# Causal attention: expert outputs added two batches ahead, the norm spread over six steps, its root by Newton's method on VectorE

## Chip, cores, metric

One core of a Trainium2 chip. The time is what the device takes for one execution of the whole program, in microseconds; the median of several runs counts. The kernel is one program of six layers; only the fifth, the causal attention, is touched.

## The reference

Six layers run over x of 4 batches of 1024 tokens with 128 channels. The ones around the change, cut to what matters:

```python
t = t + _L2_ffn_ref(_ln_t(t), ...)     # 8 experts, the best two of each token, weighted by their gates
t = t + _L3_attn_ref(_ln_t(t), W_attn, W_proj)

def _ln_t(v, eps=1e-05):
    m = mean(v, -1); s = var(v, -1)
    return (v - m) / sqrt(s + eps)

def _L3_attn_ref(x, W_attn, W_proj):   # 4 heads of 32 channels
    q, k, v = split(x @ W_attn, 3)
    att = einsum('bhqd,bhkd->bhqk', q, k) / sqrt(32)
    att = softmax(where(causal, att, lowest))
    return einsum('bhqk,bhkd->bhqd', att, v) @ W_proj
```

## The kernel before, in words

All five engines have their own instruction stream; semaphores (`wait_ge`, `then_inc`) order them. The function `attention3` (L1813) computes the fifth layer. The residual `resid` stays in SBUF as 128 partitions x 8 tiles (m) x 4 batches x 128 channels. The experts' outputs of the layer before lie in DRAM; the last step of that layer, the gated sum of two rows per token, is done here.

*Per batch.* GpSimd's `gather(b)` (L1984) fetches sixteen blocks of rows with indirect DMAs into one of two buffers `y_in`; gathers 2 and 3 wait until the buffer's earlier contents have been added. VectorE adds them to the residual in 16 instructions (`combine`, L2144, 128x128 each), counts mean and variance (`stats`, `aggregate`, L2156 to L2171), ScalarE takes the inverse root of the variance as Exp(-0.5 Ln) (`root`, L2281), VectorE forms the shift (L2176), and the eight tiles are normalized, four by VectorE (tiles 0, 1, 4, 5, L2180) and four by ScalarE (L2293). TensorE turns each half of them (`turn_x`, L2019, L2023), ScalarE copies a half from PSUM as the high part of a split (`take_x_high`, L2298), VectorE subtracts it to get the low part (`take_x_low`, L2185). TensorE then projects six pieces of q, k and v (three matmuls each, L88 to L90); ScalarE and VectorE split them again (L2278, L2207) or copy v (L2211). q and k pass through DRAM (SyncE, L1942, then loads L1930, L1934).

*Softmax steps.* A batch has 32 steps (8 query tiles x 4 heads), with widths growing from 128 to 1024 keys. Step n: scores on TensorE (L2049, causal mask L2051), the negated row maximum on VectorE (`largest`, L2216), the exponential on ScalarE (L2307), and, two steps later, transposes (L2065), copied to SBUF by VectorE (L2222) or ScalarE (L2313). Every four steps come the reciprocal of the sums (L2226, L2230), its transpose (L2091, L2319) and the output tile (L2078, L2235). After the last step the output projection (L2116) is added to the residual in two halves (L2256), and the next batch turns v (L2031) once the first half has been added.

*The order of work* is written out by hand: each engine has a `batch` function whose loop over n interleaves the steps of batch b with the preparation of batch b+1:

```python
def norm_step(b, parity, n):        # VectorE, at step n of batch b-1
    if n == 0: take_weight(b)
    if n < 4:    combine(b, parity, n // 2, n % 2)
    elif n == 4: stats(b, 0); stats(b, 1)
    elif n == 5: aggregate(b)
    elif n == 7: shift_of(b); normalize(b)
```

ScalarE has `root(b + 1)` at n = 6 and its tiles at n = 7; TensorE turns half 0 at n = 8 and half 1 at n = 12, the two copies follow at n = 9 and 13, the projections at n = 16, 20, ... 36. Batch 0 is prepared ahead of the loop; batch 3 prepares nothing. TensorE and ScalarE run batches 0 to 2 in a hardware loop (`Fori`) and batch 3 behind it; VectorE's four batches are written out. ScalarE's table loads (ACT_TABLE_LOAD) are placed automatically in front of a function whose table may not be the one loaded.

*GpSimd's queue*: gathers 0, 1, 2, the first three weight pieces of the next layer split (`split_loaded`, L155 to L161), gather 3, and then per batch a copy of k (L2005) and, for batches 1 and 2, three more pieces. *SyncE's queue*: stores and loads of q and k, with three weight loads (L153) behind each of the first three batches; a weight load waits for the split of the piece two before it, as there are two staging buffers.

*Layout.* `x_place` and `x_source` (L1856, L1857) give the order in which the turned rows are walked: SBUF holds them as (h w), 32 x 32, a PSUM bank as (w h), 16 x 32. Both are walked w first, so that a run of 32 columns of PSUM is written at a stride of 32 columns.

In the first attention layer, ScalarE's loop also enters with another table than it leaves with (L634), and a stream transpose on VectorE (L531) reads PSUM at a stride of 128 columns:

```python
cols = ps[:].rearrange("p j (c b h) -> p b h (j c)", c=4, b=B)
v.transpose(y[:, b * N:(b + 1) * N].rearrange("p (h w) -> p h w", h=H), cols[:, b])
```

Of the kernel before, what the change touches and what calls it, by code (L numbers as in the profile page):

```python
# [21 lines left out]
P = 128  # L22
# [20 lines left out]
class Program:  # L43
# [27 lines left out]
    def sb(self, name, shape, dt=F32, ctx=None):  # L71
        return (ctx or self.ctx).enter_context(self.nc.sbuf_tensor(name, shape, dt))
# [1740 lines left out]
def attention3(k):  # L1813
# [9 lines left out]
    with ExitStack() as ctx:  # L1823
# [22 lines left out]
        parts = sb("f_parts", [P, M, 6])  # L1846
        shift, twice, apart, squares, mean, ln_inv = (
            sb("f_" + n, [P, M]) for n in ("shift", "twice", "apart", "squares", "mean", "ln_inv"))
        xh, xT = sb("f_xh", [P, M, C]), Split(k, "f_xT", [P, N], ctx)
# [3 lines left out]
                                      "normed_dve", "x_turned", "x_high", "x_low"))  # L1853
        AGREE, BY_DVE, HALF = 6, (0, 1, 4, 5), M // 2
        BY_ACT = tuple(m for m in range(M) if m not in BY_DVE)
        x_place = lambda t, half: t[:].rearrange("c (h w) -> c w h", w=W)[:, 16 * half:16 * half + 16]  # L1856
        x_source = lambda bank: bank.rearrange("c (w h) -> c w h", h=H)  # L1857
        early_bank = lambda half: ps[:, 4 + half]
# [61 lines left out]
        with nc.Block() as block:  # L1920
# [60 lines left out]
            def _(pool):  # L1981
# [14 lines left out]
                pool.wait_ge(combined, 2 * M)  # L1996
                gather(2)
                weights.split_loaded(pool, g, some_weights(0))
                for b in range(1, B):
                    if b == 1:  # L2000
                        pool.wait_ge(combined, 4 * M)
                        gather(3)
                    pool.wait_ge(k_loaded, b * 64 + 64)
                    pool.wait_ge(s_ready, b * STEPS)
                    g.tensor_copy(qk[1][:, :, 0:512], next_k).then_inc(k_copied, 1)  # L2005
                    if b < 3:
                        weights.split_loaded(pool, g, some_weights(b))

            @block.tensor
            def _(pe):  # L2010
# [8 lines left out]
                def turn_x(b, half, into):  # L2019
                    pe.wait_ge(normed_act, b * HALF + HALF // 2 * half + HALF // 2)  # L2020
                    pe.wait_ge(normed_dve, b * HALF + HALF // 2 * half + HALF // 2)
                    for m in range(HALF):
                        mm = t.transpose(into[:, m * P:m * P + P], xh[:, half * HALF + m], k.ident[:])  # L2023
                    mm.then_inc(x_turned, 1)
# [108 lines left out]
            def _(dve):  # L2133
# [27 lines left out]
                def aggregate(b):  # L2161
# [8 lines left out]
                    v.tensor_tensor(squares[:], squares[:], apart[:], ALU.add).then_inc(agreed, 1)  # L2170
                    v.tensor_scalar(mean[:], twice[:], 0.5, None, ALU.mult).then_inc(agreed, 1)  # L2171

                def shift_of(b):
                    dve.wait_ge(agreed, b * AGREE + AGREE)
                    dve.wait_ge(rooted, b * 2 + 2)
                    v.scalar_tensor_tensor(shift[:], mean[:], -1.0, ln_inv[:], ALU.mult, ALU.mult).then_inc(inverted, 1)  # L2176
# [10 lines left out]

                def norm_step(b, parity, n):
                    if n == 0:
                        take_weight(b)  # L2190
                    if n < 4:
                        combine(b, parity, n // 2, n % 2)
                    elif n == 4:
                        stats(b, 0)
                        stats(b, 1)
                    elif n == 5:
                        aggregate(b)
                    elif n == 7:
                        shift_of(b)
                        normalize(b)  # L2200
# [11 lines left out]

                def batch(b, parity, last):
                    def largest(n):
# [23 lines left out]
                    for n in range(STEPS + OUT_LAG + 1):  # L2238
# [6 lines left out]
                        if n < STEPS:  # L2245
                            largest(n)
                        if n < 8 and not last:
                            norm_step(b + 1, parity, n)
                        if 0 <= n - LAG < STEPS:
# [7 lines left out]

                for n in range(8):
                    norm_step(0, 0, n)
                for half in range(2):  # L2260
                    take_x_low(0, half, early_bank(half))
                for p in range(PIECES):
                    low(0, p, early_area(p))
                for b in range(B):
                    batch(b, (b + 1) % 2, b == B - 1)

            @block.scalar
            def _(act):
                s = nc.scalar

                def high(b, p, of):
                    w, i = pieces[p]
                    if w < 2:
                        act.wait_ge(proj_ready, b * PIECES + p + 1)
                        if not isinstance(b, int):
# [3 lines left out]
                                     scale=1.0 if w else SCALE).then_inc(hi_taken, 1)  # L2279

                def root(b):  # L2281

                    act.wait_ge(agreed, b * AGREE + 5)
                    s.activation(ln_inv[:], squares[:], ACT.Ln, bias=1e-5, scale=1.0 / C).then_inc(rooted, 1)
                    act.wait_ge(rooted, b * 2 + 1)
                    s.activation(ln_inv[:], ln_inv[:], ACT.Exp, scale=-0.5).then_inc(rooted, 1)

# [12 lines left out]
                def batch(b, last):  # L2300
# [20 lines left out]
                    for n in range(STEPS + OUT_LAG):  # L2321
# [11 lines left out]
                        if n == 6 and not last:  # L2333
                            root(b + 1)
                        if n == 7 and not last:
                            normalize(b + 1)
                        if n >= TAKE_INV and (n - TAKE_INV) % 4 == 0:
                            take_inv((n - TAKE_INV) // 4)

                root(0)  # L2340
                normalize(0)
# [112 lines left out]
```

## Time and profile before

| what | us |
|---|---|
| median of 3 runs | 1163.58 |
| lowest, highest | 1159.95, 1165.12 |
| the profiled execution, its own time | 1162.47 |
| its span, first to last instruction | 1160.7 |
| TensorE, VectorE, ScalarE, GpSimd busy | 892.4, 785.0, 602.3, 244.8 |
| TensorE's mean granted clock | 0.877 of full |

Times in the rows are microseconds from the start of the span, unless marked ns. A row of a timeline gives start, duration, engine, line of the kernel, operation, what it writes and reads, and how many instructions it merges; in brackets stands how long the engine was idle before it and what ended that. PE is TensorE's matmul, PEld its weight load, DVE VectorE, ACT ScalarE, POOL GpSimd, SP SyncE, and a small q behind a name the queue that issues DMAs. Successive instructions of an engine overlap a little, so that a row of several can be shorter than their sum. In a row of windows, (x16) counts the instructions.

### The profile page before, as it was taken

How to read it: one execution, taken by the hardware profiler on the slowest of the kernel's cores; microseconds unless marked ns; L12 is line 12 of the kernel's file. 1: busy time of each engine (PE TensorE's matmuls, PEld its weight loads, DVE VectorE, ACT ScalarE, POOL GpSimd, SP SyncE). 2: the span in 40 equal slices, each digit the busy share in tenths (PEclk: the TensorE clock that was granted, in tenths of full speed). 3: DMA queues.
4: the chain of work that ended last, by engine and by line, in shares of the span. 5: the costliest groups of instructions: out<-in, count | busy, mean ns of one | idle time of the engine just before them, and what ended most of it. 6: DMA issues, size and time to landing. Idle time of an engine off the chain costs nothing. (4 is left out here: it accounts for less than half of the span.)

```text
span 1160.7 us, 20306 instructions
## 1 busy us (share of the span) xinstructions
PE 892.4 (77%) x6569; PEld 707.1 (61%) x6570; DVE 785.0 (68%) x1831; ACT 602.3 (52%) x1281; POOL 244.8 (21%) x254
## 2 busy tenths in 40 slices
PE   3599999965365389999613795885889678999998
PEld 3377877844253289999512563563566456777775
DVE  3466666696656756666434676767868755888887
ACT  0044344344424545555322763755758566888885
POOL 1494000043100164443176611001000000000000
PEclk8799999978576589999856796997999888999999
DMA  9703000000001145566219453360430005353330
GB/s 383 292 7 115 3 0 1 1 1 0 1 1 73 33 134 151 151 150 149 70 53 238 104 156 69 91 143 10 127 91 2 1 7 144 99 131 88 90 81 19
DMA packets 57466, 100.42 MB, mean 87 GB/s; under 512 B 7731, under 2 KB 29251, under 8 KB 55993
## 3 DMA queue, kind: packets, MB, share of 16 engines
q1 hardware_dynamic: 52856, 90.30, 26.6%
q0 software_dynamic: 4544, 9.32, 3.4%
q8 instruction: 33, 0.54, 0.2%
q14 instruction: 33, 0.26, 0.1%
HBM read 81.76 MB, written 17.83 MB: 86 GB/s over the span
## 5 line engine op out<-in xcount | busy, mean ns | idle before, releaser
L2307 ACT ACTIVATE f_prob<-psum,f_neg_max 128x128 f32<-128x128 f32 (+7 forms) x128 | 95.1, 743 | 80.7 <-DVE f_neg_max L2216 79.5
L2216 DVE TENSOR_REDUCE f_neg_max<-psum 128x1 f32<-128x128 f32 (+7 forms) x128 | 96.0, 751 | 27.5 <-PE psum L2051 26.6
L2065 PE MATMUL psum<-ident,f_prob 128*128 128x128 f32 x576 | 92.8, 290 | 28.1 <-DVE f_probT L2222 15.9
L1788 DVE TENSOR_TENSOR e_weighted_lo<-e_weighted,e_weighted_hi 128x512 fp32r<-128x512 f32 x128 | 88.5, 691 | 24.5 <-ACT e_weighted_hi L1722 18.6
L1716 ACT ACTIVATE e_hid<-psum,f_b 128x512 f32<-128x512 f32 x128 | 87.5, 690 | 32.6 <-PE psum L90 30.7
L1401 POOL DMA_INDIRECT e_x_in<-x_rows,e_gather_from x78 | 76.1, 976 | 108.6 <-PE psum L1423 55.2
L1784 DVE TENSOR_TENSOR e_weighted<-e_hid,e_gate_all 128x512 f32<-128x512 f32 x128 | 87.6, 685 | 9.2 <-DMA e_gate_all<-gate_rows 9.2
L2065 PEld LDWEIGHTS psum<-ident,f_prob 128*128 128x128 f32 x576 | 65.2, 148 | 34.9 <-DVE f_probT L2222 19.6
L2049 PE MATMUL psum<-f_k,f_q 128*128 128x512 f32 (+2 forms) x192 | 72.8, 436 | 14.4 <-DMA f_q<-qk_parts 14.4
L1479 ACT ACTIVATE e_gate<-psum 128x256 f32<-128x256 f32 (+1 forms) x117 | 44.7, 382 | 73.0 <-PE psum L90 73.0
L1722 ACT CAST e_weighted_hi<-e_weighted 128x512 fp32r<-128x512 f32 x128 | 78.4, 613 | 7.2 <-DVE e_weighted L1784 7.2
L1514 DVE TENSOR_TENSOR e_hidT<-e_gate,psum 128x256 f32<-128x256 f32 (+1 forms) x117 | 48.9, 418 | 40.7 <-ACT e_gate L1479 40.3
L88 PE MATMUL psum<-e_x_hi,e_w_now_hi 128*128 128x256 f32 (+1 forms) x234 | 72.8, 311 | 0.0
L1988 POOL DMA_INDIRECT f_y_in<-y_rows,pair_row x64 | 60.4, 944 | 46.3 <-DMA y_rows<-y 27.2
L634 ACT ACTIVATE b_prob<-psum,b_neg_max 128x1024 f32<-128x1024 f32 x32 | 35.7, 1115 | 64.2 <-DVE b_neg_max L573 64.2
L1444 PE MATMUL psum<-w,e_hidT 128*128 (+1 forms) x468 | 62.5, 283 | 5.6 <-DVE e_hidT L1514 2.0
L89 PE MATMUL psum<-e_x_lo,e_w_now_hi 128*128 128x256 f32 (+1 forms) x234 | 66.5, 284 | 0.0
L90 PE MATMUL psum<-e_x_hi,e_w_now_lo 128*128 128x256 f32 (+1 forms) x234 | 66.2, 283 | 0.0
L1444 PEld LDWEIGHTS psum<-w,e_hidT 128*128 128x128 f32 (+1 forms) x468 | 55.2, 191 | 13.4 <-issue 13.4
L486 PE MATMUL psum<-b_probT,b_val 128*128 128x128 f32 x512 | 62.5, 275 | 0.2 <-ACT b_attT L647 0.2
L486 PEld LDWEIGHTS psum<-b_probT,b_val 128*128 128x128 f32 x512 | 59.9, 192 | 1.8 <-issue 1.8
L2313 ACT COPY f_probT<-psum 128x384 f32<-128x384 f32 (+3 forms) x96 | 44.2, 460 | 29.8 <-PE psum L2065 29.6
(403 smaller groups left out, 2315.5 us busy)
## 6 DMA issues: line engine op xcount, KB each, us to landing
e_gate_all<-gate_rows SPq DMA_DIRECT2D x16, 1024.0 KB, 8.7
e_w_raw<-in_w SPq DMA_DIRECT2D x78, 171.0 KB
conv_xs<-in_x_rows SPq DMA_DIRECT2D x8, 1152.0 KB, 20.2
qk_parts<-y SPq DMA_DIRECT2D x32, 256.0 KB, 2.6
f_q<-qk_parts SPq DMA_DIRECT2D x32, 256.0 KB, 5.0
f_k<-qk_parts SPq DMA_DIRECT2D x20, 256.0 KB, 8.3
y_rows<-y SPq DMA_DIRECT2D x39, 128.0 KB, 1.8
conv_taps<-in_taps SPq DMA_DIRECT2D x8, 512.0 KB, 20.9
```

Source lines behind the costliest of these rows:

```text
L88: t.matmul(out, left[0], right[0], start=first, stop=False)
L486: mm = t.matmul(OUT, val[:, kb], probT[m % 2][:, kb], start=(kb == 0), stop=(kb == 7))
L1401: g.indirect_dma_start(x_in[i % 4][:, half], None, x_rows, bass.IndirectOffsetOnAxis(gather_from[:, at:at + 1], 0)).then_inc(gathered[i % ...
L1444: mm = t.matmul(Y[j % 2][:, half * C:half * C + C], hidT[j % 2][0:n, c, half * P:half * P + P], k.w2[0:n, c, bass.ds(e, 1)].rearrange("p e ...
L1716: s.activation(hid[n % HID][:], ps[:, n % 4], ACT.Gelu, bias=k.f1_b[:, n:n + 1]).then_inc(hid_taken, 1)
L1722: s.copy(w_hi[n % RING], weighted[n % RING][:]).then_inc(hi_ready, 1)
L1784: v.tensor_tensor(weighted[n % RING][:], hid[n % HID][:], gate_all[parity][:, e], ALU.mult).then_inc(multiplied, 1)
L1788: v.tensor_tensor(w_lo[n % RING], weighted[n % RING][:], w_hi[n % RING].bitcast(F32), ALU.subtract).then_inc(lo_ready, 1)
L2049: t.matmul(into, qk[0][:, h, qi * P:qi * P + P], qk[1][:, h, some], start=True, stop=(keys > lo + 512), skip_group_check=True)
L2065: mm = t.transpose(TR[:, place(n, kb)], prob[n % 4][:, kb * P:kb * P + P], k.ident[:])
L2216: v.tensor_reduce(neg_max[:, n:n + 1], sc(n), AX.X, ALU.max, negate=True).then_inc(max_ready, 1)
L2307: s.activation(prob[n % 4][:, 0:(n // HEADS + 1) * P], sc(n), ACT.Exp, bias=neg_max[:, n:n + 1], accum_out=total[:, n:n + 1]).then_inc(pro ...
```

## The change

VectorE adds all of batch 0 and, behind the projections of batch 0, all of batch 1 before the loop; batch b+2 is added in the last steps of batch b (n = 34, 36, 38). The norm's steps move forward: statistics at n = 1 and 2, aggregate at 3, root at 4 and 5, shift and tiles at 6. The root no longer uses ScalarE: VectorE scales the variance, makes a seed by shifting the bits and subtracting from a constant, and runs three rounds of Newton's method of three operations each on 128x8 values. ScalarE normalizes six tiles, at n = 6, VectorE two. GpSimd's fourth gather moves in front of the first weight split. The turned rows are walked h first.

```diff
-        AGREE, BY_DVE, HALF = 6, (0, 1, 4, 5), M // 2
+        AGREE, BY_DVE, HALF = 7, (0, 4), M // 2
+        ROUNDS = 3
+        ROOT = 2 + 3 * ROUNDS
-        x_place = lambda t, half: t[:].rearrange("c (h w) -> c w h", w=W)[:, 16 * half:16 * half + 16]
-        x_source = lambda bank: bank.rearrange("c (w h) -> c w h", h=H)
+        x_place = lambda t, half: t[:].rearrange("c (h w) -> c h w", w=W)[:, :, 16 * half:16 * half + 16]
+        x_source = lambda bank: bank.rearrange("c (w h) -> c h w", h=H)
...
                 gather(2)
+                pool.wait_ge(combined, 4 * M)
+                gather(3)
                 weights.split_loaded(pool, g, some_weights(0))
                 for b in range(1, B):
-                    if b == 1:
-                        pool.wait_ge(combined, 4 * M)
-                        gather(3)
...
-                    pe.wait_ge(normed_act, b * HALF + HALF // 2 * half + HALF // 2)
-                    pe.wait_ge(normed_dve, b * HALF + HALF // 2 * half + HALF // 2)
+                    pe.wait_ge(normed_act, b * len(BY_ACT) + len(BY_ACT) // 2 * (half + 1))
+                    pe.wait_ge(normed_dve, b * len(BY_DVE) + len(BY_DVE) // 2 * (half + 1))
...
+                    dve.wait_ge(agreed, b * AGREE + 5)
+                    v.tensor_scalar(squares[:], squares[:], 1.0 / C, 1e-5, ALU.mult, ALU.add).then_inc(agreed, 1)
+
+                def root(b, rounds):
+
+                    dve.wait_ge(agreed, b * AGREE + AGREE)
+                    if 0 in rounds:
+                        v.tensor_scalar(ln_inv[:].bitcast(U32), squares[:].bitcast(U32), 1, None,
+                                        ALU.logical_shift_right).then_inc(rooted, 1)
+                        dve.wait_ge(rooted, b * ROOT + 1)
+                        v.tensor_scalar(ln_inv[:].bitcast(U32), ln_inv[:].bitcast(U32), -1.0, float(0x5f3759df), ALU.mult,
+                                        ALU.add).then_inc(rooted, 1)
+                    for i in rounds:
+                        steps = b * ROOT + 2 + 3 * i
+                        dve.wait_ge(rooted, steps)
+                        v.tensor_tensor(ln_inv2[:], ln_inv[:], ln_inv[:], ALU.mult).then_inc(rooted, 1)
+                        dve.wait_ge(rooted, steps + 1)
+                        v.scalar_tensor_tensor(ln_inv2[:], ln_inv2[:], -0.5, squares[:], ALU.mult, ALU.mult).then_inc(rooted, 1)
+                        dve.wait_ge(rooted, steps + 2)
+                        v.scalar_tensor_tensor(ln_inv[:], ln_inv2[:], 1.5, ln_inv[:], ALU.add, ALU.mult).then_inc(rooted, 1)
...
-                def norm_step(b, parity, n):
-                    if n == 0:
-                        take_weight(b)
-                    if n < 4:
-                        combine(b, parity, n // 2, n % 2)
+                def combine_all(b):
+                    take_weight(b)
+                    for half in range(2):
+                        for q in range(2):
+                            combine(b, b % 2, half, q)
+
+                def norm_step(b, n):
+                    if n == 1:
+                        stats(b, 0)
+                    elif n == 2:
+                        stats(b, 1)
+                    elif n == 3:
+                        aggregate(b)
                     elif n == 4:
-                        stats(b, 0)
-                        stats(b, 1)
+                        root(b, range(0, 1))
                     elif n == 5:
-                        aggregate(b)
-                    elif n == 7:
+                        root(b, range(1, ROUNDS))
+                    elif n == 6:
                         shift_of(b)
                         normalize(b)
...
+                        if b + 2 < B:
+                            if n == STEPS + 2:
+                                take_weight(b + 2)
+                                combine(b + 2, b % 2, 0, 0)
+                            elif n == STEPS + 4:
+                                combine(b + 2, b % 2, 0, 1)
+                            elif n == STEPS + OUT_LAG:
+                                combine(b + 2, b % 2, 1, 0)
+                                combine(b + 2, b % 2, 1, 1)
...
-                for n in range(8):
-                    norm_step(0, 0, n)
+                combine_all(0)
+                for n in range(7):
+                    norm_step(0, n)
...
                     low(0, p, early_area(p))
+                combine_all(1)
...
-                def root(b):
-
-                    act.wait_ge(agreed, b * AGREE + 5)
-                    s.activation(ln_inv[:], squares[:], ACT.Ln, bias=1e-5, scale=1.0 / C).then_inc(rooted, 1)
-                    act.wait_ge(rooted, b * 2 + 1)
-                    s.activation(ln_inv[:], ln_inv[:], ACT.Exp, scale=-0.5).then_inc(rooted, 1)
...
                         if n == 6 and not last:
-                            root(b + 1)
-                        if n == 7 and not last:
                             normalize(b + 1)
```

## Rows read from the trace of the kernel before

**Rows 1.** Windows, batch 1: length, PE, PEld, DVE, ACT, POOL busy, clock, DMA share, GB/s.

```profile
704.50:783.40 78.90, 59.02 (x570) 40.47 (x570) 58.03 (x128) 46.71 (x111) 7.58 (x7) 0.87 0.36 90
```

**Rows 2.** VectorE's timeline: first and ninth maximum of batches 0, 1, 3 (start, duration).

```profile
628.65 0.29 DVE L2216 TENSOR_REDUCE f_neg_max<-psum 128x1 f32<-128x128 f32 x1 [13.94 <-PE psum L2051]
...
642.76 0.55 DVE L2216 TENSOR_REDUCE f_neg_max<-psum 128x1 f32<-128x384 f32 x1
...
704.55 0.28 DVE L2216 TENSOR_REDUCE f_neg_max<-psum 128x1 f32<-128x128 f32 x1
...
722.93 0.55 DVE L2216 TENSOR_REDUCE f_neg_max<-psum 128x1 f32<-128x384 f32 x1
...
862.21 0.48 DVE L2216 TENSOR_REDUCE f_neg_max<-psum 128x1 f32<-128x128 f32 x2
...
868.76 0.55 DVE L2216 TENSOR_REDUCE f_neg_max<-psum 128x1 f32<-128x384 f32 x1
```

**Rows 3.** Windows of line L2153 in batches 0, 1: length, DVE busy, clock, DMA share, GB/s.

```profile
628.00:643.00 15.00, 4.54 (x16) 0.50 1.00 227
704.50:723.00 18.50, 8.79 (x16) 0.58 0.04 15
```

**Rows 4.** Timeline, one addition beside one subtraction of GpSimd.

```profile
705.63 1.43 DVE L2153 SCALAR_TENSOR_TENSOR resid<-f_y_in,f_weight,resid 128x128 f32<-128x128 f32 x1
705.64 1.26 POOL L161 TENSOR_TENSOR f_lo<-f_stage,f_hi 128x512 fp32r<-128x512 f32 x1
```

**Rows 5.** Timeline of batch 1: root, normalizing, turning (idle time and its end in brackets).

```profile
718.70 1.28 ACT L2284 ACT_TABLE_LOAD   x1
...
721.83 0.17 DVE L2176 SCALAR_TENSOR_TENSOR f_shift<-f_mean,f_ln_inv 128x8 f32<-128x8 f32 x1 [2.74 <-ACT f_ln_inv L2286]
...
722.34 1.64 ACT L2293 ACTIVATE f_xh<-resid,f_shift,f_ln_inv 128x128 f32 x4
...
724.36 1.09 PE L2023 MATMUL psum<-ident,f_xh 128*128 128x128 f32 x4 [4.43 <-ACT f_invT L2319]
```

**Rows 6.** Groups by line and shape: busy us, mean ns | idle before, releaser.

```profile
L2278 ACT ACTIVATE y<-psum 128x512 fp32r<-128x512 f32 x16 | 9.5, 592 | 5.2 <-PE psum L90 4.8
...
L2298 ACT CAST f_xT_hi<-psum 128x512 fp32r<-128x512 f32 x8 | 8.1, 1040 | 2.8 <-PE psum L2023 2.8
...
L2286 ACT ACTIVATE f_ln_inv<-f_ln_inv 128x8 f32<-128x8 f32 x4 | 0.8, 209 | 0.0
...
L2207 DVE SCALAR_TENSOR_TENSOR y<-psum,y 128x512 fp32r<-128x512 f32 x16 | 11.1, 692 | 17.5 <-ACT y L2278 17.5
...
L2185 DVE TENSOR_TENSOR f_xT_lo<-psum,f_xT_hi 128x512 fp32r<-128x512 f32 x8 | 8.7, 1095 | 14.4 <-ACT f_xT_hi L2298 14.4
...
L531 DVE STREAM_TRANSPOSE y<-psum 128x1024 f32<-128x1024 f32 x4 | 4.6, 1218 | 0.8 <-PEq L202 0.8
```

**Rows 7.** VectorE's timeline: two dependent tiny operations.

```profile
716.97 0.15 DVE L2168 SCALAR_TENSOR_TENSOR f_apart<-f_apart 128x8 f32<-128x8 f32 x1
717.16 0.17 DVE L2170 TENSOR_TENSOR f_squares<-f_squares,f_apart 128x8 f32<-128x8 f32 x1
```

**Rows 8.** VectorE's timeline at the end of batch 0.

```profile
700.83 0.69 DVE L2211 COPY f_vT<-psum 128x512 f32<-128x512 f32 x1 [3.00 <-PE psum L90]
...
703.05 0.69 DVE L2256 TENSOR_TENSOR resid<-resid,psum 128x512 f32<-128x512 f32 x1 [1.25 <-PE psum L2116]
```

**Rows 9.** ScalarE's timeline: a load in the first attention; batch 1's first exponential.

```profile
106.67 1.28 ACT L634 ACT_TABLE_LOAD   x1
...
704.87 0.37 ACT L2307 ACTIVATE f_prob<-psum,f_neg_max 128x128 f32<-128x128 f32 x1 [5.69 <-DVE f_neg_max L2216]
```

**Rows 10.** Timelines of GpSimd and SyncE's queue.

```profile
644.20 0.29 POOL L159 CAST gate_hi<-f_stage 128x128 fp32r<-128x128 f32 x1 [10.60 <-DMA f_stage<-in_gate]
...
651.09 0.94 POOL L1988 DMA_INDIRECT f_y_in<-y_rows,pair_row  x1 [0.30 <-issue]
...
661.63 0.80 SPq L1942 DMA_DIRECT2D qk_parts<-y  x2
```

More of the change, by code:

```diff
@@ L1846, in attention3 @@
         parts = sb("f_parts", [P, M, 6])
-        shift, twice, apart, squares, mean, ln_inv = (
-            sb("f_" + n, [P, M]) for n in ("shift", "twice", "apart", "squares", "mean", "ln_inv"))
+        shift, twice, apart, squares, mean, ln_inv, ln_inv2 = (
+            sb("f_" + n, [P, M]) for n in ("shift", "twice", "apart", "squares", "mean", "ln_inv", "ln_inv2"))
         xh, xT = sb("f_xh", [P, M, C]), Split(k, "f_xT", [P, N], ctx)
@@ L2171, in aggregate @@
                     v.tensor_scalar(mean[:], twice[:], 0.5, None, ALU.mult).then_inc(agreed, 1)
+                    dve.wait_ge(agreed, b * AGREE + 5)
[16 more added lines that the diff above has]
+                        v.scalar_tensor_tensor(ln_inv[:], ln_inv2[:], 1.5, ln_inv[:], ALU.add, ALU.mult).then_inc(rooted, 1)
                 def shift_of(b):
                     dve.wait_ge(agreed, b * AGREE + AGREE)
-                    dve.wait_ge(rooted, b * 2 + 2)
+                    dve.wait_ge(rooted, b * ROOT + ROOT)
                     v.scalar_tensor_tensor(shift[:], mean[:], -1.0, ln_inv[:], ALU.mult, ALU.mult).then_inc(inverted, 1)
@@ L2211, in low, with batch @@
                         v.tensor_copy(vT[:, some_of(i)], of).then_inc(proj_taken, 1)
-                def batch(b, parity, last):
+                def batch(b, last):
                     def largest(n):
@@ L2246, in batch @@
                             largest(n)
-                        if n < 8 and not last:
-                            norm_step(b + 1, parity, n)
+                        if not last:
+                            norm_step(b + 1, n)
+                        if b + 2 < B:
[7 more added lines that the diff above has]
+                                combine(b + 2, b % 2, 1, 1)
                         if 0 <= n - LAG < STEPS:
@@ L2263, in _ @@
                     low(0, p, early_area(p))
+                combine_all(1)
                 for b in range(B):
-                    batch(b, (b + 1) % 2, b == B - 1)
+                    batch(b, b == B - 1)
             @block.scalar
@@ L2338, in batch @@
                             take_inv((n - TAKE_INV) // 4)
-                root(0)
                 normalize(0)
```

## The prediction

> **What bounds the kernel now.** One core, four batches of causal attention in a row; only this stage is touched, so I read the busy time per batch first, then VectorE's timeline, and last what it and the others waited for. In a whole batch no engine is full: of 78.9 us TensorE is busy 59, VectorE 58, ScalarE 47 [rows 1]. The bound is a ring per softmax step: scores, row maximum (VectorE), exponential (ScalarE), transposes, copies. Whatever stands in a queue of the ring delays all. From the first maximum of a batch to its ninth, eight short steps take 14.1 us in batch 0, 18.4 us in batch 1 (batch 2 is the same within 0.1) and 6.5 us in batch 3, which prepares no successor [rows 2]. That difference is what the change works on.
>
> It has three parts. (a) Sixteen gated additions stand among the steps: 4.54 us in batch 0 but 8.79 us in batch 1 [rows 3]. The surplus is a clash with GpSimd: an addition of 0.34 us that begins beside GpSimd's 1.26 us subtraction lasts 1.43 us, until that one ends [rows 4]. (b) The root by Ln and Exp costs ScalarE two table loads of 1.28 us and two operations of 0.21 us [rows 5, 6]; VectorE stands still for 2.74 us and TensorE, whose transposes of the normed rows wait for ScalarE's queue, for 4.43 us [rows 5]. (c) Each half of the turned rows is copied by ScalarE in 1.04 us and subtracted by VectorE in 1.10 us, one after the other; the same 512 columns written contiguously take 0.59 and 0.69 us [rows 6].
>
> **The change, part by part.** *Additions moved.* Batch 1's go behind batch 0's projections, where VectorE then waits 13.9 us for the first scores [rows 2]. Sixteen at 0.28 us, the pace of 4.54 / 16, are 4.5 us; their last operands land about 2.5 us after the gather, which has room before those scores. Cost zero; without that cover it would be 4.5 us. Batches 2 and 3 are added at the ends of batches 0 and 1. The first eight (2.3 us, with the weight copy 2.5) fit into the 3.0 us for which VectorE waits before the last value piece. The last eight (2.3 us) stand before the output sums, where only 1.25 us is idle [rows 8]: the first sum is 1.0 us late, but 0.3 us of waiting between the two sums absorbs part (1.50 us from the first sum to the next maximum for two of 0.6 us pace [rows 2, 8]). Next late is the next batch's first maximum, +0.7 us, twice. GpSimd's subtractions run just behind that maximum [rows 4], so the moved additions end before them.
>
> *Root by Newton.* Twelve dependent operations (scaling, two for the seed, nine in three rounds) at the 0.19 us from one dependent tiny operation to the next [rows 7]: 2.3 us, all on VectorE, against 2.98 us on ScalarE and the 2.74 us stall. The two-input ones can meet GpSimd's subtraction.
>
> *Normalizing.* VectorE drops two tiles (some 0.6 us, at the additions' pace), ScalarE gets two more: four take 1.64 us [rows 5], so 0.385 us pace, +0.77 us, begun one step earlier.
>
> *Table loads.* Ln is gone, but the loop is now entered with the table of the previous stage and left with that of Exp, so I expect one load of 1.28 us before the first exponential of each looped batch: the first attention does this, its load running in front of the wait [rows 9]. Here ScalarE idles 5.69 us at that place [rows 9]. Three loads remain of eight, cost zero; uncovered they would be 3.8 us.
>
> *Sum for batch 0,* with S the first maximum. Scores 2 and 3 still come from TensorE, whose value turning and ScalarE's copy of it pace the first steps, so the fourth maximum stays at about S+4.2: here the freed time is idle. Then: aggregate 0.7, maximum 0.33, first round with seed 1.0, copy 0.2, maximum 0.33, two rounds 1.2, reciprocal and spread 0.35, maximum 0.33: about S+8.8. The shift 0.2, ScalarE's exponential 0.5, six tiles 2.3, then copy, exponential and copy 0.85: TensorE's turning starts at S+12.7. The same point was at S+15.5 (in batch 1 724.36 minus 704.55, less the 4.3 us of clashes [rows 2, 3, 5]). Gain 2.8 us.
>
> *Batches 1 and 2.* By the same walk from +0.7, but GpSimd splits weights at their start (rows 4 are 1.1 us behind the first maximum, and the 4.25 us of surplus say that it goes on for several), and now aggregate and Newton's first round meet it. Two waits of at most 1.26 us each are likely: I put 1.8 us. Turning starts at about 718.7 instead of 724.36: gain 5.6 us each, the boundary included; 7.8 without any clash, 3 if nearly every two-input operation waits.
>
> *Layout of the copies.* Writes become runs of 16 columns, reads of PSUM take a stride of 32 columns. The nearest row is the stream transpose of 1024 columns, which reads PSUM at a stride of 128 columns in 1.22 us, 1.19 ns a column against 1.35 for contiguous 0.69 / 512 [rows 6]. I take the contiguous prices: -0.45 us and -0.40 us per half, in series, both halves of each looped batch on the ring: 6 x 0.85 = 5.1 us. Bounds: 0 (the read costs what the write did) and 5.1.
>
> *Before batch 0.* The chain 12 x 0.19 = 2.3 replaces one exposed load and two operations, 1.28 + 0.42 + two handovers = 1.9: +0.4; two more tiles +0.77; copies -0.85: +0.3 us. Bounds -0.4 and +1.3.
>
> *GpSimd and SyncE.* The fourth gather goes in front of the first weight split: its sixteen transfers (0.94 us and a gap of 0.30 each) start at 633.6, where GpSimd waited 10.6 us, and the split moves from 644.2 to about 653.6 [rows 10]. SyncE's third weight load waits for that split; behind it stand the stores of the next batch's pieces, now first issued at 661.6 [rows 10] and by this sum at about 657. Piece 0 is split by 654.4: 2.7 us to spare, cost zero. The late halves of q and k share the DMA with the gather and are needed only at the seventeenth score.
>
> Sum: +0.3 - 2.8 - 2 x 5.6 - 5.1 = -18.8 us. The profiled run took 1162.5 us (span 1160.7), 1.1 below the median of 1163.6; I apply the difference to the median: 1144.8 us.
>
> **Two rules weighed.** The strided PSUM read is priced above by the stream transpose. The Trainium skill (SBUF — State Buffer, Door 1: The DMA port swizzle) says that SBUF has 16-byte lines and PSUM 8-byte ones, and that non-contiguous PSUM access slows matmuls greatly. For the old strided writes the trace agrees (1.04 against 0.59); carried over to reads by ScalarE and VectorE it would speak against this change and makes the slow rival below.
>
> The clash is priced above from rows 4. The Trainium skill (SBUF — State Buffer, Who interferes with whom) calls the pair of ports that both use an exclusive lock held for a whole instruction, taken by VectorE where both inputs lie in SBUF. The trace agrees (1.43 us). By that rule an operation of 0.17 us can wait as long as one of 0.34, which is the 3 us end of batches 1 and 2.
>
> **Rivals.** *Reads as dear as the old writes:* layout worth nothing, prologue +0.85: -18.8 + 6.0 = -12.8, 1150.8. For it: no row shows ScalarE reading PSUM at a stride.
> *The ring hides half:* TensorE's clock is 0.5 to 0.6 of full in these stretches [rows 3], and if the scores or ScalarE pace steps 4 to 8 rather than VectorE, about 3 of the 5.6 us are lost twice, and 1.5 of batch 0's 2.8: 1152.
> *No clash, faster clock:* aggregate and Newton slip between GpSimd's instructions, +2.2 us twice, and with TensorE never idle 4 us, its clock does not fall in batches 1 and 2, up to 1 us each: 1138.5.
> *Slower:* the stride makes each half's pair of copies take four times the contiguous price, 5.1 us instead of 2.1: 7 x 3.0 = +21 against the -13.7 that is left: 1171. It decides from about 2 us more per pair. Against it stands the stream transpose.
> *The change doesn't do what it says:* the loads stay inside the steps (each of the three first exponentials late by 1.28 us or more) and the clash eats the rest: about 1160.
>
> **How the numbers follow.** Forecast 1144.8: 0.58, own range 1140 to 1149. Reads dear 0.13; half hidden 0.10; no clash 0.11; slower 0.04; undone 0.04. The range takes in all cases but the last two and leaves slack for the unknown bounds: 1136 to 1154. About 0.5% (5.8 us) is what a measurement here can tell from no change. Faster by more than that: 0.92; within: 0.04; slower: 0.04.
>
> **What would show it.** In the changed profile: VectorE's ninth maximum about 10.5 us behind the first in batch 0 and about 11 to 12 in batches 1 and 2; no Ln load, one Exp load per looped batch inside ScalarE's wait; the two copies at 0.6 and 0.7 us; batch 1's additions inside the wait before the first scores; the last eight additions of batches 0 and 1 with no idle time before the sums; tiny operations of up to 1.3 us beside GpSimd. It is wrong if the copies stay above 1 us, if TensorE still idles over 3 us before turning the normed rows, or if SyncE's stores wait for a weight split.

## The result, and the profile after

The changed kernel takes 1143.63 us (median of 4 runs, 1143.11 to 1143.86) beside 1163.92 us (4 runs) for the kernel before on the same chip: ratio 0.9831, 95% interval 0.9807 to 0.9855. The forecast was 1144.8. The profiled run took 1143.55 us, its span is 1141.8 us, 18.9 below the one of before. That sum hides steps that went otherwise, so the ledger comes first. It counts from a batch's first maximum; "turning" is TensorE's first transpose of the next batch's normed rows, and the fourteenth maximum comes just behind both of its halves.

| us | batch 0, before / after | batch 1 | batch 2 | forecast |
|---|---|---|---|---|
| first maximum to turning | 15.54 / 12.74 | 19.81 / 13.72 | 19.84 / 13.28 | -2.8, -6.3, -6.3 |
| turning to fourteenth maximum | 10.88 / 8.55 | 9.56 / 7.87 | 9.58 / 8.21 | -1.7 each |
| from there to the next first maximum | 49.48 / 50.85 | 49.44 / 49.82 | 49.43 / 49.42 | +0.7, +0.7, 0 |
| whole batch | 75.90 / 72.14 | 78.81 / 71.41 | 78.85 / 70.91 | -3.8, -7.3, -8.0 |

The three batches lose 19.10 us. The last batch and what follows take the same (298.49 and 298.54 us). What is left, 0.15 us, lies ahead of batch 0, whose first maximum stands at 628.65 and now 628.80. That is chance: the changed trace reached the stage 1.4 us earlier (the first `stats` at 595.87 instead of 597.29), in code that both kernels share, and lost 1.6 us from there on.

Windows over batch 1, beside [rows 1]: the same instructions on TensorE, at a higher clock.

```profile
700.94:772.35 71.41, 57.54 (x570) 39.50 (x570) 56.06 (x137) 45.11 (x110) 7.55 (x8) 0.93 0.40 99
```

VectorE's timeline, first steps of batch 1.

```profile
704.11 1.07 DVE L2165 TENSOR_TENSOR f_apart<-f_parts 128x8 f32<-128x8 f32 x1
705.10 0.16 DVE L2166 TENSOR_TENSOR f_squares<-f_parts 128x8 f32<-128x8 f32 x1
...
706.08 0.51 DVE L2180 TENSOR_SCALAR f_ln_inv<-f_squares 128x8 uint32<-128x8 uint32 x1
706.62 0.17 DVE L2183 TENSOR_SCALAR f_ln_inv<-f_ln_inv 128x8 uint32<-128x8 uint32 x1
706.82 1.11 DVE L2188 TENSOR_TENSOR f_ln_inv<-f_ln_inv 128x8 f32<-128x8 f32 x1
...
710.54 0.16 DVE L2197 SCALAR_TENSOR_TENSOR f_shift<-f_mean,f_ln_inv 128x8 f32<-128x8 f32 x1
```

GpSimd's timeline beside it.

```profile
703.88 1.28 POOL L161 TENSOR_TENSOR f_lo<-f_stage,f_hi 128x512 fp32r<-128x512 f32 x1
705.95 0.61 POOL L159 CAST f_hi<-f_stage 128x512 fp32r<-128x512 f32 x1 [0.79 <-DMA f_stage<-in_f]
706.64 1.27 POOL L161 TENSOR_TENSOR f_lo<-f_stage,f_hi 128x512 fp32r<-128x512 f32 x1
```

Three of the small operations wait (a "clash" from here on): two end with GpSimd's subtractions (705.16 and 707.91), one with its cast (706.56). Their surplus over 0.16 to 0.17 us is 0.91 + 0.34 + 0.94 = 2.2 us; in batch 2 it is 1.8. The forecast had put 1.8.

ScalarE and TensorE, where [rows 5] had a stall of 4.43 us: the root is gone from ScalarE, six tiles take 2.40 us, and TensorE idles 2.18 us before the turning.

```profile
711.12 2.40 ACT L2325 ACTIVATE f_xh<-resid,f_shift,f_ln_inv 128x128 f32 x6
```

```profile
714.66 1.11 PE L2024 MATMUL psum<-ident,f_xh 128*128 128x128 f32 x4 [2.18 <-ACT f_invT L2351]
```

Groups by line and shape, beside [rows 6]: both copies of the turned rows now cost what contiguous ones do.

```profile
L2206 DVE TENSOR_TENSOR f_xT_lo<-psum,f_xT_hi 128x512 fp32r<-128x512 f32 x8 | 5.5, 691 | 15.9 <-ACT f_xT_hi L2330 15.9
...
L2330 ACT CAST f_xT_hi<-psum 128x512 fp32r<-128x512 f32 x8 | 4.7, 583 | 3.1 <-PE psum L2024 3.0
```

VectorE's timeline: batch 1's additions ahead of batch 0; the end of batch 0; the copy that spreads the reciprocals, in batch 0.

```profile
614.37 4.29 DVE L2154 SCALAR_TENSOR_TENSOR resid<-f_y_in,f_weight,resid 128x128 f32<-128x128 f32 x16
628.80 0.29 DVE L2244 TENSOR_REDUCE f_neg_max<-psum 128x1 f32<-128x128 f32 x1 [10.14 <-PE psum L2052]
...
657.38 1.28 DVE L2258 COPY f_inv_wide<-f_inv 128x128 f32<-128x128 f32 x1
...
693.98 2.19 DVE L2154 SCALAR_TENSOR_TENSOR resid<-f_y_in,f_weight,resid 128x128 f32<-128x128 f32 x8
696.83 0.69 DVE L2239 COPY f_vT<-psum 128x512 f32<-128x512 f32 x1 [0.66 <-PE psum L90]
...
697.66 2.17 DVE L2154 SCALAR_TENSOR_TENSOR resid<-f_y_in,f_weight,resid 128x128 f32<-128x128 f32 x8
699.74 1.28 DVE L2293 TENSOR_TENSOR resid<-resid,psum 128x512 f32<-128x512 f32 x2
700.94 0.48 DVE L2244 TENSOR_REDUCE f_neg_max<-psum 128x1 f32<-128x128 f32 x2
```

The first sixteen lie wholly in a wait, with 10.14 us to spare. At the batch's end nothing is idle ahead of the output sums ([rows 8] had 1.25), and from the value copy to the next first maximum it is 700.94 - 696.83 = 4.11 us against 704.55 - 700.83 = 3.72: +0.39, where +0.7 was forecast. The copy of the reciprocals normally takes 0.23 us; at 657.38 it takes 1.28, beside GpSimd's subtraction of the moved weight split. Nothing in the forecast stood for that: +1.05 us in batch 0. GpSimd's timeline there:

```profile
657.32 1.26 POOL L161 TENSOR_TENSOR f_lo<-f_stage,f_hi 128x512 fp32r<-128x512 f32 x1
```

ScalarE's timeline: one table load a looped batch is left, inside a wait (two more stand at 695.35 and 766.73). SyncE's queue: the first stores of the next pieces are issued at 656.61. The third weight load, which waits for the moved split, holds the queue only until 654.4, so they don't wait for it.

```profile
612.27 1.28 ACT L2339 ACT_TABLE_LOAD   x1
```

```profile
634.25 20.13 SPq L153 DMA_DIRECT2D f_stage<-in_f  x2
656.61 0.93 SPq L1944 DMA_DIRECT2D qk_parts<-y  x2
```

**The clock.** Windows of TensorE in batch 1 of the changed kernel, then of the one before (columns: length, busy, granted clock, DMA share, GB/s). 0.50 is the level of 1.2 GHz, 1.00 that of 2.4.

```profile
706.94:707.94 1.00, 0.00 (x0) 0.84 0.00 0
707.94:716.94 9.00, 5.10 (x27) 0.50 0.00 1
716.94:717.94 1.00, 1.00 (x12) 0.54 0.00 0
717.94:718.94 1.00, 1.00 (x11) 1.00 0.00 0
```

```profile
706.55:707.55 1.00, 0.00 (x0) 0.91 0.00 0
707.55:727.55 20.00, 8.87 (x42) 0.50 0.04 13
727.55:728.55 1.00, 0.60 (x4) 0.85 0.00 0
```

Before, the clock stood at the low level for 20.5 us of this batch, after for 10.2. A window with a mean of 0.54 changed level at 0.92 of its length, so it came back at 717.86, 3.2 us behind the turning; before, at 727.85, 3.5 us behind it.

### The profile page after: what moved, and what is told of

Same layout as the page of the kernel before. It is cut to its first block and busy times, and to the rows that moved or that the text cites. A ratio compares the mean times of both kernels' runs of the same rounds, so it can differ in the third digit from the quotient of the medians.

```text
span 1141.8 us, 20344 instructions
## 1 busy us (share of the span) xinstructions
PE 888.9 (78%) x6568; PEld 704.9 (62%) x6570; DVE 782.3 (69%) x1871; ACT 594.7 (52%) x1276; POOL 243.2 (21%) x254
## 5 line engine op out<-in xcount | busy, mean ns | idle before, releaser
L2050 PE MATMUL psum<-f_k,f_q 128*128 128x512 f32 (+2 forms) x192 | 70.7, 425 | 14.8 <-DMA f_q<-qk_parts 14.8
L2066 PEld LDWEIGHTS psum<-ident,f_prob 128*128 128x128 f32 x576 | 64.4, 146 | 26.8 <-DVE f_probT L2250 18.6
```

The source lines that it names most:

```text
L2066: mm = t.transpose(TR[:, place(n, kb)], prob[n % 4][:, kb * P:kb * P + P], k.ident[:])
```

## The experiments

All times are medians of several rounds, set against the kernel before on the same chip, whose medians were 1163.58 (e1 to e4), 1164.59 (e5 to e8), 1161.94 (e9 to e11) and 1163.84 us (e12). Intervals are of the ratio to it. "Batches" is the time from the first maximum of batch 0 to that of the last one in the trace: 233.56 us before, 214.46 after; it leaves out what comes earlier, which differs by several us between traces of kernels that share it. A trace is of one execution: those of e1 and e6 are the slowest of their runs (1154.95 and 1147.05 us), those of e4, e7 and e9 the lowest (1139.33, 1155.58 and 1144.25), so that what the batches of two traces differ by and what the medians differ by can stand apart. "The missed clash" below is that of the reciprocals' copy in batch 0 (1.05 us), which e2, e4, e6, e8, e9 and e11 escape by a shift of some tenths.

**e1: everything but the layout.**

```diff
-x_place = ... "c (h w) -> c h w" ...[:, :, 16 * half:16 * half + 16]
+x_place = ... "c (h w) -> c w h" ...[:, 16 * half:16 * half + 16]
```

> The changed kernel with the old walk of the turned rows (w first, writes at a stride). Theory: the layout is on the ring, the two copies of a half take 1.04 and 1.10 us again instead of 0.58 and 0.69, in series, 0.85 us for each of six halves and once before batch 0: about +6 us, 1149.6. If all that was gained between the turning and the thirteenth step (2.3 us a batch, 1.7 expected) is the layout's: +8, 1151.5. Rival: VectorE and TensorE wait in these places anyway and the layout is worth under 1 us: 1144.5.

1152.31 us, 0.9894 (0.9866 to 0.9922); batches 224.08. Taking the layout out of the changed kernel costs 9.6 us in the batches and 8.7 by the medians, against 5.1 forecast. Part of it lies in batch 0 behind the fourteenth maximum (52.36 us against 50.85), where the clock fell a second time and stayed low for 6.8 us, with TensorE busy throughout. VectorE waited 2.18 us there for ScalarE's copy of the first projected piece instead of 1.09. The window of the low clock (length; PE, PEld, DVE, ACT, POOL busy; clock, DMA share, GB/s):

```profile
655.52:662.34 6.82, 6.82 (x42) 4.19 (x41) 3.71 (x6) 3.72 (x10) 2.07 (x3) 0.50 0.03 13
```

**e7: the layout alone,** put into the kernel before.

> The kernel before with the new walk of the turned rows alone. Theory: 0.85 us for each half, 1.7 a batch, and up to 3.0 a batch as the run that undid it showed, once more 0.85 before batch 0: -6 to -10 us, 1154 to 1158. Rival: the layout was worth that much only behind the earlier turning: -3 or less.

1159.29 us, 0.9958 (0.9943 to 0.9974); batches 229.12: -4.4 there, and -0.9 in the copies ahead of batch 0. By itself it is worth what was forecast. That it is worth twice as much on top of the rest goes with the clock, below.

**e8: the additions alone,** two batches ahead with the fourth gather, in the kernel before (steps, root on ScalarE and layout kept).

> The kernel before with the additions two batches ahead and the fourth gather moved, the norm still at steps 4 to 7, root on ScalarE, old layout. Theory: the additions cost little in batch 0, where scores pace the first steps (0.3 us), and their clash with GpSimd (4.3 us) in batches 1 and 2; the boundary gives 0.4 back twice: turning at about +15.3 in each, -8.5 us, 1155. Rival: all of VectorE's freed time counts, 4.5 + 2 x 8.8: -20, 1144, and the earlier steps of the norm are worth nothing.

1153.97 us, 0.9916 (0.9899 to 0.9932); batches 223.74. Beside e1 (all but the layout: 224.08) the trace shows no gain by root and steps on top of the additions with the old layout. Both traces have one batch in which the clock fell again behind the fourteenth maximum (e1's batch 0, e8's batch 2, where it costs 1.4 us), and these about cancel. The medians put e1 1.7 us below e8, with intervals that overlap, so a small gain is not ruled out. The turning came at +14.8, +13.4 and +13.9 us in e8, at +12.9, +13.8 and +13.6 in e1: in batches 1 and 2 the small operations lose to GpSimd what the earlier root wins.

**e3: the additions back among the steps.** The norm's steps and the fourth gather go back with them (statistics at step 4, aggregate at 5, root at 6, tiles at 7); Newton's root, six tiles on ScalarE and the layout stay.

```diff
 def norm_step(b, n):
...
+    if n < 4:
+        combine(b, b % 2, n // 2, n % 2)
...
```

> The changed kernel with the additions, the norm's steps and the fourth gather where they were before; Newton's root in one piece at step 6, new layout, six tiles on ScalarE. Theory: the turning comes 2.4 us later in batch 0 and 5.7 later in batches 1 and 2, where the additions meet GpSimd again; 0.4 us at two boundaries and 1.05 us of a clash in batch 0 go: +12, 1155. Rival: the freed time was mostly idle in the first steps (scores pace them), and the move is worth 5 us or less: 1148.

1159.48 us, 0.9965 (0.9952 to 0.9977); batches 228.73. Additions, steps and gather together are the largest part, larger than expected (14.3 us in the batches); e8 puts the additions and the gather alone, with the old layout, at 9.8.

**e2: the root on ScalarE** again, in the place the change gives it.

```diff
-                    elif n == 4:
-                        root(b, range(0, 1))
-                    elif n == 5:
-                        root(b, range(1, ROUNDS))
...
+                        if n == 4 and not last:
+                            root(b + 1)
```

> The changed kernel with the root by Ln and Exp on ScalarE at step 4, all else as changed. Theory: the root is now asked for two steps ahead of its use, and ScalarE's two loads (3.0 us) fill idle time of steps 4 to 6 (2.5 us): batch 0 loses about 0.8 us, batches 1 and 2, where Newton's operations wait for GpSimd, gain about 0.5 each, before batch 0 half a microsecond is gained: 1143 to 1144.5, so that Newton's method by itself is worth nothing. Rival: the 2.74 us stall of the kernel before comes back in three batches: +8, 1152.

1143.01 us, 0.9822 (0.9800 to 0.9844); batches 213.67, the missed clash being all of the 0.8 us less. In this kernel's time Newton's method is worth nothing. ScalarE's timeline in batch 1 shows both loads back:

```profile
706.18 1.28 ACT L2317 ACT_TABLE_LOAD   x1
707.48 0.21 ACT L2317 ACTIVATE f_ln_inv<-f_squares 128x8 f32<-128x8 f32 x1
707.71 1.28 ACT L2319 ACT_TABLE_LOAD   x1
709.00 0.21 ACT L2319 ACTIVATE f_ln_inv<-f_ln_inv 128x8 f32<-128x8 f32 x1
```

The root is done at 709.21 - 700.56 = 8.7 us behind the first maximum, in the changed kernel at 709.94 - 700.94 = 9.0 us. Twelve operations without a table load end no earlier than the two loads do, because VectorE's softmax operations stand between them and GpSimd stops them twice. e2 has its clashes too, one of them now at the reciprocals' copy of batches 1 and 2 (1.22 and 1.17 us):

```profile
706.22 1.22 DVE L2252 COPY f_inv_wide<-f_inv 128x128 f32<-128x128 f32 x1
```

In batch 0, where neither kernel clashes ahead of the turning, Newton's root does bring it 0.74 us earlier (+12.74 against +13.48). The stretch behind it gives that back (8.55 against 7.88).

**e4: four of the eight tiles on VectorE,** as before the change.

```diff
-AGREE, BY_DVE, HALF = 7, (0, 4), M // 2
+AGREE, BY_DVE, HALF = 7, (0, 1, 4, 5), M // 2
```

> The changed kernel with four tiles normalized by VectorE and four by ScalarE, as before the change. Theory: ScalarE's 2.4 us of tiles are in the chain to the turning, while VectorE waits 3.4 us for the high part: 0.77 us less in each of three batches and up to 0.5 before batch 0: -2.5 us, 1141. Rival: VectorE's two more tiles delay the eighth maximum and with it the exponential in front of the turning: no difference or +1.

1143.72 us, 0.9831 (0.9807 to 0.9854); batches 212.16. The turning is 0.8 to 1.0 us earlier in all three, but batches 1 and 2 end only 0.09 and 0.05 us earlier; the clock came back no sooner (+17.7 and +18.1 us). Batch 0 won 2.16, of which 1.0 is the missed clash. The median shows nothing of it; this trace is the lowest of the five runs.

**e5: the weight split of batches 1 and 2 held back** until the ninth score.

```diff
                     if b < 3:
+                        pool.wait_ge(s_ready, b * STEPS + 9)
                         weights.split_loaded(pool, g, some_weights(b))
```

> The changed kernel with GpSimd's weight split of batches 1 and 2 held back until the tenth score of the batch. Theory: aggregate and Newton's first round no longer wait for GpSimd (about 2 us of VectorE in each of the two batches), and the turning comes at +12.7 us as in batch 0 instead of +13.7 and +13.3: -1 to -2 us, 1142. Rival: the split then meets VectorE's copy of the reciprocals, a copy from SBUF to SBUF that waited 1.05 us in batch 0 of the changed kernel: no gain, or +1.

1143.36 us, 0.9827 (0.9811 to 0.9844); batches 212.76: no gain on the chip that can be told. VectorE's timeline in batch 1 has no waits left in the root, and one elsewhere:

```profile
704.25 0.16 DVE L2166 TENSOR_TENSOR f_apart<-f_parts 128x8 f32<-128x8 f32 x1
...
705.70 0.17 DVE L2189 TENSOR_TENSOR f_ln_inv<-f_ln_inv 128x8 f32<-128x8 f32 x1
...
715.63 1.06 DVE L2259 COPY f_inv_wide<-f_inv 128x128 f32<-128x128 f32 x1
...
719.86 0.69 DVE L2245 TENSOR_REDUCE f_neg_max<-psum 128x1 f32<-128x512 f32 x1 [1.52 <-PE psum L2053]
```

The turning is 2.2 and 1.8 us earlier (+11.52, +11.47), yet the batches are 0.2 and 0.85 us shorter. In batches 1 and 2 the clash has moved to the reciprocals' copy (+0.8 each), and in batch 1 VectorE waits for scores at the low clock (1.52 us): windows of TensorE show it low until 720.91, 8.3 us behind the turning.

```profile
703.07:704.07 1.00, 0.58 (x5) 0.88 0.00 0
704.07:719.07 15.00, 10.72 (x56) 0.50 0.06 18
...
720.07:721.07 1.00, 1.00 (x7) 0.58 0.00 0
```

**e6: useless transposes at six steps,** to keep TensorE busy, in every batch.

```diff
+                        if 3 <= n <= 8:
+                            for i in range(4):
+                                t.transpose(ps[:, 6, P:2 * P], k.ident[:], k.ident[:])
```

> The changed kernel with four useless transposes of the identity on TensorE in each of steps 3 to 8 (into columns that nobody reads), 24 more instructions a batch. Theory: the granted clock, which falls to 0.5 six to seven us into batches 1 and 2 and comes back at +17, is on the ring: kept at 1.0 it shortens the turning (1.11 us to 0.65) and the matmuls behind it: -1 to -1.5 us in each of batches 1 and 2: 1141. Rival: the useless work (24 at 0.11 to 0.22 us) stands in front of scores and delays them, +2 or more; or the clock falls all the same.

1146.54 us, 0.9841 (0.9826 to 0.9855). The batches are 1.2 us shorter (213.26; 0.9 of it is the missed clash), although the ninth maximum is over 1 us later in each; the last batch, which has nothing to win, and what follows take 2.4 us more.

**e9: such transposes only where TensorE waits for the norm,** 18 ahead of the fifth score's transposes, 9 ahead of the turning.

> The changed kernel with useless transposes on TensorE put only where it waits for the norm: 18 of 0.06 to 0.12 us each into the idle 3.3 us ahead of the fifth score's transposes, 9 into the idle 2.2 us ahead of the turning of the normed rows, in batches 0, 1 and 2. Nothing useful is done earlier. Theory (the level of TensorE's clock after the norm decides what a batch costs): the turning stays at +12.7, +13.7 and +13.3 us from the first maximum, the granted clock does not fall at +6.5 us in batches 1 and 2, or comes back before +17, and a batch is 0.5 to 1.5 us shorter: 1141 us. Rival (the clock is a consequence, the softmax ring behind the turning waits for VectorE and ScalarE): same time within 0.5 us or some tenths later by the work put in, 1143.5 to 1145.

1146.03 us, 0.9860 (0.9843 to 0.9878); batches 215.71. The clock did come back earlier (at +16.4 and +15.5 us in batches 1 and 2, after +16.9 and +17.2), but what the theory hung on that failed: batch 0 is 0.7 us shorter only for the missed clash, batches 1 and 2 are 1.2 and 0.7 us longer. The nine stand behind a wait for the reciprocals in TensorE's queue and so began late, at 712.36, and the turning came 1.0 to 1.3 us later in all three.

```profile
703.83 2.95 PE L2096 MATMUL psum<-ident 128*128 128x128 f32 x18
...
712.36 2.18 PE L2096 MATMUL psum<-ident 128*128 128x128 f32 x9 [2.41 <-ACT f_invT L2359]
714.34 1.06 PE L2024 MATMUL psum<-ident,f_xh 128*128 128x128 f32 x4
```

**e10: e4 and e5 together.**

> Both single steps at once: four of the eight tiles normalized by VectorE, and GpSimd's weight split of batches 1 and 2 held back until the ninth score. Theory (each moves the turning of the normed rows up, by 0.85 and by 2.2 us in batches 1 and 2, and each was given back behind it while TensorE's clock stayed at 0.5): the turning comes at about +10.7 us, the clock comes back no earlier than +17 us, and the time is that of either alone, 1142 to 1143.5. Rival (the pieces add up): 3.0 us less in each of batches 1 and 2 and 1.0 in batch 0, about 1137.

1138.8 us, 0.9792 (0.9771 to 0.9812); batches 208.89, 5.6 us below the changed kernel, where e4 and e5 alone had 2.3 and 1.7. The theory fell: the clock's return is not tied to +17 us. Two things had held e5 back and are gone in batches 1 and 2: the clash at the reciprocals' copy (0.23 us again, against 1.06 and 1.02) and the late clock. The turning came at +10.74 and +10.72, and the clock 3.8 and 3.4 us behind it (windows of batch 1, first maximum at 700.60):

```profile
707.60:708.60 1.00, 0.82 (x6) 0.86 0.00 0
708.60:714.60 6.00, 4.40 (x24) 0.50 0.14 45
714.60:715.60 1.00, 1.00 (x9) 0.73 0.00 0
715.60:716.60 1.00, 1.00 (x13) 1.00 0.00 0
```

**e11: e10 with the transposes of e9.**

> The two earlier turnings and the useless transposes together. Theory (the clock holds the gain back): with TensorE busy ahead of the turning the clock returns earlier, and what the earlier turning gives is kept, 3 to 5 us below the changed kernel, 1138 to 1141. Rival (the clock has no part): the time of the kernel without the useless transposes, or above it.

1138.65 us, 0.9786 (0.9766 to 0.9807); batches 209.14: as e10. Batch 0, where the clock stayed high from +6.5 us on, is 1.9 us shorter (0.85 of it the missed clash), the other two together 2.2 longer. Filling does not pay in the sum.

**e12: e10 with GpSimd's order of before in batch 0.**

```diff
+weights.split_loaded(pool, g, some_weights(0))
 pool.wait_ge(combined, 4 * M)
 gather(3)
-weights.split_loaded(pool, g, some_weights(0))
```

> Four tiles on VectorE and the late weight split as before, and GpSimd's order of before in batch 0: the first split ahead of the fourth gather. Theory (the moved split met VectorE's copy of the reciprocals, 1.20 to 1.28 us instead of 0.23): that copy takes 0.23 us again, batch 0 is 1.0 us shorter behind its thirteenth maximum (49.5 to 49.8 us instead of 50.8), the rest stays: 1137.5 to 1138. Rival (the last sixteen gather transfers, now after 645 us, delay something else, or the split meets another small operation there): no gain, or later by up to 1 us.

1137.7 us, 0.9785 (0.9765 to 0.9805), the lowest of all, though its interval covers that of e10. What the edit was for is plain in VectorE's timeline (the expectation counts maxima from zero): the copy takes 0.23 us again, and batch 0 behind its fourteenth maximum 49.82 instead of 50.80.

```profile
658.04 0.23 DVE L2259 COPY f_inv_wide<-f_inv 128x128 f32<-128x128 f32 x1
```

## Why the prediction came out as it did, point by point

**Batch 0's turning** was forecast at +12.7 and stood at +12.74; the ninth maximum at +10.21 (10.5 forecast). The walk holds at its marks (fourth maximum at +4.15, the seventh done at +8.75), though the terms as written add up to 8.6 and not 8.8.

**Batches 1 and 2's turning** came 0.2 us later and 0.2 us earlier than forecast (+13.72, +13.28 against 13.5 from their own first maximum). Two clashes at 1.8 us became three at 2.2 and 1.8. e5, with no clash there, reaches +11.5: so the clash term was sized rightly. But the text doesn't give 13.5: its own walk, 12.7 from the first maximum, with 1.8 of clashes is 14.5, a gain of 4.6 us a batch and not 5.6, and 1146.8 in the sum. The missing 1.0 us was put there without a term. The trace has it: in batches 1 and 2 the first two maxima come back to back and the fourth stands at +2.97, not at +4.15 as in batch 0. So the hit to 0.2 us was in part luck. The rival that the ring hides half of it has nothing for it: all of 2.8, 6.1 and 6.6 us came at the turning.

**But the credit was shared out wrongly.** The text gave the root by Newton a stall of 2.74 us to remove, and e2 gets the same time with Ln and Exp at step 4. The stall of before came from where the root stood, right ahead of its use; asked for two steps earlier, most of it is covered. In the old place Newton's root is no cure either: e3 (Newton, six tiles on ScalarE) turns at +15.6, +19.3 and +19.4 us, e7 (Ln and Exp, four tiles) at +15.6, +19.4 and +19.5. As two more tiles there cost 0.8 to 1.0 us by e4, an estimate for the root alone is that much, not 2.74. And e8 shows that the additions alone bring the turning to +13.4 and +13.9 us in batches 1 and 2. There, with the old layout, its trace leaves root and steps nothing to add (e1).

**Layout:** right where it is compared like with like. The copies fell to 583 and 691 ns, and in batch 1, where the clock came back 3.5 and 3.2 us behind the turning, the stretch behind it lost 9.56 - 7.87 = 1.69 us against 1.7. In all it lost 5.4 against 5.1, since batch 0's clock came back sooner (8.6, now 4.6 us behind the turning). The rival of dear strided reads had nothing for it. By the Trainium skill (SBUF — State Buffer, Door 1: The DMA port swizzle) a PSUM access that is not contiguous slows matmuls; carried over to reads by ScalarE and VectorE it is not borne out by 583 and 691 ns.

**The batches' end:** mis-sized, +0.39 for +0.7.

**The cost of moving gather and split was put at nothing; it was 1.05 us.** The forecast looked at who waits for GpSimd through semaphores (SyncE had its 2.2 us to spare) and not at what runs beside the split in its new place. e12 gives the 1.0 back. Batch 0 still fitted, by luck: its turned rows won 0.65 more than forecast and the batch's end cost 0.3 less.

**Ahead of batch 0:** +0.3 forecast, +1.6 measured from the first summary to the first maximum (31.36, now 32.93 us). Up to the first value of a low piece it is 11.89 and 12.57: +0.7, inside the bounds given. The runs split it: Newton +0.86 (e2: 11.71 against 12.57), two more tiles on ScalarE +0.68 (e4: 11.89), copies -0.89 (e7: 11.00 against 11.89). The forecast had 0.4, 0.77 and -0.85; the chain of twelve takes 2.7 us and not 2.3, at 0.20 to 0.32 us an operation there. The other 0.9 us lie between the low piece and the first scores, a way through DMA that took from 18.6 to 20.8 us in the traces of kernels that share it; what sets it is open. In the span none of this shows, as the changed trace reached the stage 1.4 us earlier: the sum of 18.8 against 18.9 us measured owes that much to chance.

**The rival "no clash, faster clock"** did not come about. The clashes stayed. Its condition for the clock was met, as TensorE's longest idle stretch in the first steps of batch 1 was 3.33 us where the kernel before had 4.78 and 4.43, and the clock fell all the same; only it was low for 10.2 us and not 20.5.

## What to carry to other kernels

Before an operation is made cheaper, try asking for it earlier: here two table loads two steps ahead of their use cost nothing in the kernel's time. When work moves to another time on GpSimd, list what VectorE runs there, tiny operations above all, and not only who waits by semaphore. Two edits that each seem worth nothing (ratios 0.9831 and 0.9827, beside 0.9831 for the changed kernel) can be worth over 4 us together (0.9792), when a clash and the clock stand between them and the end; so judge them by where the marks in the trace move, and try them together.

## What was not expected of the hardware

**What an earlier turning is worth goes with the clock.** How many us behind the turning the clock came back, and what the stretch from the turning to the fourteenth maximum took:

| layout | back behind the turning: stretch, us |
|---|---|
| old | 3.2: 9.58 (before); 3.5: 9.56 (before); 3.9: 9.60 (e8); 6.1: 10.42 (e1); 6.4: 10.39 (e8); 8.0: 10.83 (e1); 8.6: 10.88 (before); 8.9: 10.93 (e1); 9.3: 10.94 (e8) |
| new | high throughout: 7.35 (e11); 3.2: 7.87 (after); 3.8: 8.15 (e10); 4.6: 8.55 (after); 5.3: 8.80 (e7); 6.1: 9.13 (e7); 8.3: 9.06 (e5, less 0.83 for the clash) |

The batches not listed fit in within 0.2 us, but for batch 0 of e3 (3.4: 8.46) and of e6 (5.1: 8.38, the clock having been high before) and batch 2 of e5 (5.4: 9.16, with a clash). So a late return costs up to some 1.8 us a batch (9.13 against 7.35). That the clock is the cause is read from this order; no run moves the clock and nothing else. It accounts for most of e1: the layout proper at 1.3 to 1.7 us, a return 8 and 9 us behind the turning in batches 1 and 2 instead of 3 to 4 (some 1.3 us each), and the second fall of the clock in batch 0, shown at e1. What makes the clock return at +14.5 us in e10 and at +19.8 in e5 is open: e6, e9 and e11 show that more transposes on TensorE bring it back sooner or keep it up, at about their own cost.

**A copy with one input can wait for GpSimd too.** The copy of the reciprocals (0.23 us) took 1.28, 1.06 and 1.20 us beside its subtractions (after, e5, e10), and an operation on 8 columns with one input 0.51 instead of 0.17 beside its cast. The Trainium skill (SBUF — State Buffer, Who interferes with whom) counts copies and operations with a scalar among those that can, where their operands allow it, take the shared pair of ports, so that they contend with GpSimd; by that rule, the traces agree.
